# Softmax in an early-fusion transformer kernel: one exponential per head and image, with bias and sum on ScalarE, and a power moved on GpSimd

### What is the reference?

```python
h = tok(x); h = concatenate([h, txt])                       # (32, 69, 256)
n = layernorm(h)
q, k, v = n @ Wq, n @ Wk, n @ Wv                            # 16 heads of 64
scores = einsum('bqhd,bkhd->bhqk', q, k) / 8 + position_bias
probs = softmax(scores)                                     # over 69 keys
h = h + einsum('bhqk,bkhd->bqhd', probs, v) @ Wo
n = layernorm(h)
h = h + top-2 mixture of 8 experts: (silu(n @ Wu) * (n @ Wv)) @ Wo, weighted by softmax of the top two logits
```

### What was edited?

The exponential of a pair becomes eight of 69x69, one for each head and image, each with -SCALE times the maximum as bias and its sum over keys written by ScalarE. GpSimd's subtraction and VectorE's sum go away; VectorE multiplies the maxima by -SCALE in an instruction of its own. In body 1, round 0, GpSimd's power of the norm comes after the second multiplication instead of between the two. In round 2, where no patch tile is left (body 6), the next q and k jobs move ahead of the first transposes; in the last body one job of the output projection moves behind them. The split of `Wtok` moves from body 1 (rounds 2, 3) to body 2 (rounds 1, 2).

```diff
@@ -85,10 +85,12 @@
         parts = (qk0 + qk1, [], [])
     elif r == 2 and k < 0:
         parts = (v + woa[:1] + xf + woa[1:], qk0 + qk1, vback)
+    elif r == 2 and tok:
+        parts = (v + wT + up[3] + xf + woa, qk0 + qk1, vback)
     elif r == 2 and b < LAST:
-        parts = (v + wT + up[3] + xf + (woa if tok else woa[:1]), qk0 + qk1, vback)
+        parts = (v + wT + up[3] + xf + woa[:1] + qk0, qk1, vback)
     elif r == 2:
-        parts = (v + wT + up[3] + vback + woa, [], [])
+        parts = (v + wT + up[3] + vback + woa[:1], woa[1:], [])
     elif b < 0:
         parts = (qk0 + v + qk1 + tok, vback, [])
     elif b == 0:
@@ -211,6 +213,7 @@
         mx = [sb(f"mx{i}", [S, 2 * GB]) for i in range(2)]
         sm = [sb(f"sm{i}", [S, 2 * GB]) for i in range(2)]
         rc = [sb(f"rc{i}", [S, 2 * GB]) for i in range(2)]
+        top_score = sb("top_score", [S, 2 * GB])
         PT = [sb(f"PT{i}", [S, 2, COLS]) for i in range(2)]
         ctxT = pair_of("ctxT", [P, PAIRS, COLS])
 
@@ -267,9 +270,8 @@
         dense_done, side_a = sem("dense_done"), sem("side_a")
         taken = [sem(f"bank{i}_taken") for i in range(BANKS)]
 
-        scores_done, scores_summed, max_ready, shifted, exp_done, sum_ready, recip_ready, probs_ready = map(
-            sem, ("scores_done", "scores_summed", "max_ready", "shifted", "exp_done", "sum_ready", "recip_ready",
-                  "probs_ready"))
+        scores_done, scores_summed, max_found, max_ready, exp_done, recip_ready, probs_ready = map(
+            sem, ("scores_done", "scores_summed", "max_found", "max_ready", "exp_done", "recip_ready", "probs_ready"))
         probsT_done, probsT_ready, ctx_hi = map(sem, ("probsT_done", "probsT_ready", "ctx_hi"))
 
         x_hi_ready, x_split, Wtok_hi, Wtok_split = map(sem, ("x_hi_ready", "x_split", "Wtok_hi", "Wtok_split"))
@@ -794,9 +796,14 @@
                 act.copy(sT[0][:, t, :], act_f[:, t, :]).then_inc(s_hi, 1)
 
             def exp(m):
-                act.wait_ge(shifted, m + 1)
+
+                act.wait_ge(max_ready, m + 1)
+                at_least(act, recip_ready, m - 1)
                 pr = prob[m % 2]
-                act.activation(pr[:], pr[:], ACT.Exp, scale=SCALE).then_inc(exp_done, 1)
+                for i in range(2 * GB):
+                    last = act.activation(pr[:, i, :], pr[:, i, :], ACT.Exp, bias=mx[m % 2][:, i:i + 1], scale=SCALE,
+                                          accum_out=sm[m % 2][:, i:i + 1])
+                last.then_inc(exp_done, 1)
 
             def context_high_part(m):
                 context_done(act, m)
@@ -933,8 +940,8 @@
                         act.wait_ge(x_loaded[0], 16 * (b + 3))
                         act.wait_ge(dense_done, Job("tok", b + 2, 0).number + 1)
                         act.copy(x_parts[0][:], xt[0][:]).then_inc(x_hi_ready, 1)
-                    if b == 1 and r in (2, 3):
-                        half = slice(3 * (r - 2), 3 * (r - 2) + 3)
+                    if b == 2 and r in (1, 2):
+                        half = slice(3 * (r - 1), 3 * (r - 1) + 3)
                         act.copy(Wtok_parts[0][:, half, :], Wtok[:, half, :]).then_inc(Wtok_hi, 1)
                     if (b, r) == (0, 3):
                         act.wait_ge(gate_const, 16)
@@ -1197,17 +1204,18 @@
                                   bias[:, 2 * p:2 * p + 2, :].unsqueeze(2).to_broadcast((S, 2, GB, S)),
                                   ALU.add).then_inc(scores_summed, 1)
                 dve.wait_ge(scores_summed, m + 1)
-                dve.tensor_reduce(mx[m % 2][:], prob[m % 2][:], AX.X, ALU.max).then_inc(max_ready, 1)
+                at_least(dve, exp_done, m - 1)
+                dve.tensor_reduce(top_score[:], prob[m % 2][:], AX.X, ALU.max).then_inc(max_found, 1)
+                dve.wait_ge(max_found, m + 1)
+                dve.tensor_scalar(mx[m % 2][:], top_score[:], -SCALE, None, ALU.mult).then_inc(max_ready, 1)
 
             def context_low_part(m):
                 dve.wait_ge(ctx_hi, m + 1)
                 job = Job("ctx", *divmod(m, PAIRS))
                 lo_part(ctxT[1][:, m % PAIRS, :], psD[:, job.bank, 0:COLS], ctxT[0][:, m % PAIRS, :]).then_inc(taken[job.bank], 1)
 
-            def keys_summed(m):
+            def sums_inverted(m):
                 dve.wait_ge(exp_done, m + 1)
-                dve.tensor_reduce(sm[m % 2][:], prob[m % 2][:], AX.X, ALU.add).then_inc(sum_ready, 1)
-                dve.wait_ge(sum_ready, m + 1)
                 dve.reciprocal(rc[m % 2][:], sm[m % 2][:]).then_inc(recip_ready, 1)
 
             def front_rows(out, rows, i):
@@ -1279,13 +1287,13 @@
                     if r == 1 and b + 1 < GROUPS:
                         front_stats(b + 1, (b + 2,))
                     if r == 0 and b < 2:
-                        keys_summed(ahead[0])
+                        sums_inverted(ahead[0])
                         if back:
                             dense("aback", b - 1, 0)
                             dense("aback", b - 1, 1)
                         else:
                             piece(split[0])
-                        keys_summed(ahead[1])
+                        sums_inverted(ahead[1])
                         if back:
                             back_stats(b - 1)
                             piece(split[0])
...
@@ -1392,9 +1400,9 @@
                             for i in split[1:]:
                                 piece(i)
                             dense("wob", b, 1)
-                    if b == 1 and r in (2, 3):
-                        half = slice(3 * (r - 2), 3 * (r - 2) + 3)
-                        dve.wait_ge(Wtok_hi, r - 1)
+                    if b == 2 and r in (1, 2):
+                        half = slice(3 * (r - 1), 3 * (r - 1) + 3)
+                        dve.wait_ge(Wtok_hi, r)
                         lo_part(Wtok_parts[1][:, half, :], Wtok[:, half, :], Wtok_parts[0][:, half, :]).then_inc(Wtok_split, 1)
                     if (b, r) == (0, 3):
                         dve.wait_ge(gate_hi, 1)
@@ -1421,12 +1429,6 @@
             def low_part(g, t):
                 pool.wait_ge(s_hi, g * FT + t + 1)
                 pool.tensor_tensor(sT[1][:, t, :], act_f[:, t, :], sT[0][:, t, :].bitcast(F32), ALU.subtract).then_inc(s_lo, 1)
-
-            def shifted_scores(m):
-                pr = prob[m % 2]
-                pool.wait_ge(max_ready, m + 1)
-                pool.tensor_tensor(pr[:], pr[:], mx[m % 2][:].unsqueeze(2).to_broadcast((S, 2 * GB, S)),
-                                   ALU.subtract).then_inc(shifted, 1)
 
             def normal_probs(m):
                 pr = prob[m % 2]
@@ -1483,13 +1485,11 @@
                     if b < 0 and r == 3:
                         pool.wait_ge(piece_split, 3)
                         add_bias(b + 3)
-                    for p in ahead:
-                        shifted_scores(p)
                     if r == 1 and b + 1 < GROUPS:
                         power("front", b + 1)
                     if ahead:
                         normal_probs(ahead[0])
-                    if back and r == 0:
+                    if b >= 2 and r == 0:
                         power("back", b - 1)
                     if back and r == 1:
                         gating(b - 1, 0)
@@ -1497,6 +1497,8 @@
                         low_part(b - 1, 0)
                     if ahead:
                         normal_probs(ahead[1])
+                    if (b, r) == (1, 0):
+                        power("back", b - 1)
                     if back and r == 3:
                         low_part(b - 1, 1)
                     if back and r == 1:
```

### Where does the old version spend its time?

How to read it: one execution, slowest core, us unless ns; L and a number is a source line. 1 busy time by engine, 2 the same in 40 slices (tenths; PEclk the granted TensorE clock), 3 DMA queues, 4 the chain that set the end, 5 groups by cost and what they waited for, 6 DMA issues and landing times.

```text
span 502.4 us, 13793 instructions
## 1 busy us (share of the span) xinstructions
PE 487.6 (97%) x5488; PEld 468.3 (93%) x5488; DVE 365.6 (73%) x813; ACT 292.2 (58%) x704; POOL 233.6 (46%) x240
## 2 busy tenths in 40 slices
PE   8999999899999999999999999999999999999995
PEld 6898899799999999999999999999999999999985
DVE  2777866858587986879577985879587885668573
ACT  3167567447656665566656665566655575656642
POOL 3356533434364553635464553636464454534522
PEclk9999999979999999999999999999999999999999
DMA  5445104100201120101201210101200101001100
GB/s 200 155 136 181 51 23 118 44 2 3 57 14 40 58 57 4 54 17 42 57 4 51 59 43 16 54 14 46 57 1 12 58 23 26 1 17 33 48 23 24
DMA packets 17005, 24.16 MB, mean 48 GB/s; under 512 B 1715, under 2 KB 13326, under 8 KB 16910
## 3 DMA queue, kind: packets, MB, share of 16 engines
q1 hardware_dynamic: 16696, 22.82, 16.0%
q10 hardware_dynamic: 246, 0.46, 0.3%
HBM read 19.74 MB, written 4.58 MB: 48 GB/s over the span
## 4 chain that ended last, share of the span: by engine, by line
PE 85%; DVE 5%; ACT 3%; POOL 3%; issue 2%; DVEq 0%; POOLq 0%; ACTq 0%
PE psD L479 18%; PE psD L481 16%; PE psD L480 16%; PE psD L619 7%; PE psP L601 7%; PE psP L608 6%; PE psD L529 5%; PE psD L505 3%; POOL prob L1434 1%; PE psD L625 1%; PE psD L589 1%; DVE prob L1195 1%; PE psD L510 1%; ACT V L762 1%; PE psD L555 1%
## 5 line engine op out<-in xcount | busy, mean ns | idle before, releaser
L1428 POOL TENSOR_TENSOR prob<-prob,mx 69x552 f32<-69x552 f32 x64 | 71.7, 1120 | 163.1 <-DVE mx L1200 163.1
L479 PE MATMUL psD<-XT_hi,Wqkv_hi 128*128 128x276 f32 x384 | 117.0, 305 | 0.2 <-DVE XT_lo L947 0.2
L481 PE MATMUL psD<-XT_hi,Wqkv_lo 128*128 128x276 f32 x384 | 112.2, 292 | 0.0
L480 PE MATMUL psD<-XT_lo,Wqkv_hi 128*128 128x276 f32 x384 | 111.4, 290 | 0.0
L1434 POOL TENSOR_TENSOR prob<-prob,rc 69x552 f32<-69x552 f32 x64 | 77.5, 1216 | 29.7 <-DVE rc L1211 29.5
L479 PEld LDWEIGHTS psD<-XT_hi,Wqkv_hi 128*128 128x128 f32 x384 | 72.8, 190 | 3.0 <-issue 0.4
L480 PEld LDWEIGHTS psD<-XT_lo,Wqkv_hi 128*128 128x128 f32 x384 | 73.0, 190 | 0.0
L481 PEld LDWEIGHTS psD<-XT_hi,Wqkv_lo 128*128 128x128 f32 x384 | 72.7, 189 | 0.0
L1195 DVE TENSOR_TENSOR prob<-psP,bias 69x552 f32<-69x552 f32 x64 | 46.2, 723 | 32.1 <-PE psP L601 31.8
L804 ACT CAST ctxT_hi<-psD 128x276 fp32r<-128x276 f32 x64 | 24.9, 389 | 46.0 <-PE psD L619 42.9
L1209 DVE TENSOR_REDUCE sm<-prob 69x8 f32<-69x552 f32 x64 | 45.6, 713 | 4.8 <-ACT prob L799 4.3
(11 more groups left out here) (221 smaller groups left out, 1190.0 us busy)
## 6 DMA issues: line engine op xcount, KB each, us to landing
gate_rows<-spread SPq DMA_DIRECT2D x14, 276.0 KB, 4.3
xt<-xp SPq DMA_DIRECT2D x9, 384.0 KB, 4.1
out<-gate_rows SPq DMA_DIRECT2D x7, 276.0 KB
stage<-wqkv SPq DMA_DIRECT2D x5, 384.0 KB, 3.4
h_res<-h SPq DMA_DIRECT2D x4, 276.0 KB
xt<-h SPq DMA_DIRECT2D x4, 276.0 KB
pos_rows<-posx SPq DMA_DIRECT2D x8, 128.0 KB, 4.0
text<-txt SPq DMA_DIRECT2D x8, 128.0 KB, 4.3
```

The source lines that it names most:

```text
L479: pe.matmul(out_ap, w[0], x[0], start=first, stop=False)
L480: pe.matmul(out_ap, w[0], x[1], start=False, stop=False)
L481: return pe.matmul(out_ap, w[1], x[0], start=False, stop=last)
L1428: pool.tensor_tensor(pr[:], pr[:], mx[m % 2][:].unsqueeze(2).to_broadcast((S, 2 * GB, S)), ALU.subtract).then_inc(shifted, 1)
```

### How long did it take before?

| | |
|---|---|
| median of 3 executions | 500.92 us (500.87, 500.92, 504.03) |
| profiled execution, its span | 504.12 us, 502.4 us |
| busy, of the span | PE 487.6 us (97%), DVE 365.6 (73%), ACT 292.2 (58%), POOL 233.6 (46%) |
| granted TensorE clock in 40 slices, tenths | 9999999979999999999999999999999999999999 |
| chain that ended last | PE 85%, DVE 5%, ACT 3%, POOL 3% |
| L1195 DVE add of the bias, L1200 DVE maximum | 723 ns, 724 ns, 64 times each |
| L1428 POOL subtraction | 1120 ns, 64 times |
| L799 ACT exponential, 69x552 | 665 ns, 64 times |
| L1209 DVE sum over keys | 713 ns, 64 times |
| L1434 POOL multiplication | 1216 ns, 64 times |

### What was expected?

The prediction took TensorE to bound the kernel. From 500.9 us it took off 2.2 us for the removed wait and added 1 us for small waits: 499.7 us, range 495.5 to 508.

### Faster or slower?

The edit cost 12.6% of the run time.

| | before | after |
|---|---|---|
| median | 500.89 us (6 executions) | 563.39 us (6 executions) |
| ratio | | 1.126, interval 1.121 to 1.130 |
| profiled execution, its span | 504.12 us, 502.4 us | 565.54 us, 563.8 us |
| TensorE busy | 487.6 us (97%) | 505.5 us (90%) |

The account below looks back on a forecast made before the run.

Parts of the forecast that it names:

- TensorE sets the time, and the change matters where TensorE waits: Whole kernel: TensorE is busy all 60 us from 300 to 360 us; the change pays or costs only through its waits.
- The moved power gives 2.2 us, and most executions have no clock loss: Body 1: moving GpSimd's power removes a TensorE wait, -2.2 us at most; fast runs have the wait without most clock loss.
- Eight small exponentials take 1.6 to 2.4 us: ScalarE's softmax, each pair: 0.2 to 0.3 us per small exponential, 1.6 to 2.4 us for eight, replacing one of 0.67 us.
- A block of 2 us just fits between evictions, +1 us for small waits: ScalarE's PSUM evictions: 0.76 us apart, four banks give about 3 us, so a 2 us block fits; +1 us allowed.
- Total load: ScalarE over the whole kernel: 64 pairs add 60 to 110 us to its 292, still under TensorE's 488.
- The strongest way to the other side: Rounds with up-projections: sums make eight take 3 us, banks return late, about 2 us for each of seven groups: near 513 us.

### Why was the prediction wrong?

The prediction said 499.7 us, between 495.5 and 508; the changed kernel took 563.4 us.

**The main cause.** ScalarE's softmax work takes 2.7 us for each pair of heads, 0.57 us before, and that delays the evictions that give TensorE its PSUM banks back. That ScalarE's longer work is the cause is shown: with the old softmax and the new order of jobs the kernel took 496.2 us; with six idle small exponentials added behind each large one, a block of 2.6 us in all, and 0.3 us of waits of TensorE for probabilities, it took 559.3 us; the changed kernel takes 563.4 us. That the delay acts through the banks is read from TensorE's waits: those for ScalarE grew from 1.3 to 36.5 us, the longest sums for its copies of vT (12.8 us), gT (7.3 us) and Q (6.7 us), and its idle time grew by 43.5 us in all. Steps from the kernel before to the changed one, each a kernel of its own:

```
step                                                      us    difference
kernel before                                          500.1
new order of the jobs only                             496.2        -3.9
+ eight exponentials with bias, sum on VectorE         520.6       +24.4
+ sum over keys from ScalarE (= the change)            563.4       +42.8
```

The steps hold in this order only: with six idle exponentials in each block the old order of jobs took 558.5 us and the new one 559.3 us, so the 3.9 us are no gain any more where the blocks are long.

**TensorE sets the time, and the change matters where TensorE waits: right.** Before the change it was busy for all of its time in the middle of the kernel. Of the 61.4 us by which the profiled span grew, 43.5 us are its idle time, and 17.9 us are longer busy time for the same matmuls, about 11 of them the clock by an estimate from the mean granted clocks (0.991 and 0.972).

**The moved power gives 2.2 us, and most executions have no clock loss: the wait right, the clock wrong.** The new order alone gave 3.9 us (0.2 to 1.1% of the kernel), the other moved jobs included, and the 2.21 us wait is gone. In the profiled execution before, the granted clock was at 0.50 for about 7 us behind that wait. The prediction took the 3.2 us by which this execution was longer than the quickest as the price of the clock. The recorded clocks say otherwise: of the 16 executions of the kernel before with a recorded clock, five had a mean granted clock of 0.998 and took 497.6 to 498.6 us, and eleven had 0.988 to 0.993 and took 500.1 to 504.1 us. So most had the loss, of about 2 us, and against the five without it the new order (496.2 us) gains about 2 us, the wait. The profiled execution's extra time lay mostly elsewhere: its first addition of the bias started at 29.8 us, and at 26.1 us in the profiled execution with the new order alone, whose program is the same up to there.

**Eight small exponentials take 1.6 to 2.4 us: the step that failed first.** They take 2.7 us. Each exponential with a bias from memory starts the next instruction 0.245 us later, inside the estimate of 0.2 to 0.3 us. What the sum of the prediction left out is that the sum over keys is read by a second instruction, 192 ns long and 0.09 us from start to start. An extra cost of the sum was named as the way to a slower kernel, and given too little weight. The page "ScalarE: Activation LUTs" of the Trainium skill, section "What ACT_TABLE_LOAD costs", gives an activation with a bias from memory as 280 ns + 0.833 ns a column, with 93 ns overlapped back to back; worked out from that, an estimate for 69 columns is 337 ns and 0.244 us from start to start. The trace agrees (344 ns, 0.245 us).

**A block of 2 us just fits between evictions, +1 us for small waits: the step that cost most.** It doesn't fit. The softmax block (ScalarE's uninterrupted work for one pair) against the time, all with the new order of the jobs; "three idle" and "six idle" are the old softmax with so many small exponentials that nobody reads behind each large one:

```
block, us    0.57    1.6 (three idle)    1.96 (sum on VectorE)    2.6 (six idle)    2.7 (the change)
time, us    496.2    510.7               520.6                    559.3             563.4
loss, us        0     14.5                24.4                     63.1              67.2
```

The third column also has VectorE and GpSimd differ; it lies between its neighbours all the same. The first microsecond costs 14 us, the second about 49. Counting banks against the spacing of evictions (four banks, 0.76 us apart, 3 us) took each block as if it stood alone before free banks. In the third round of body 5 two blocks follow with only two evictions between, 5.94 us in all against 2.06 us before, and that round alone lost 3.8 us. Against the profiled execution with the new order alone, bodies 0, 1 and 6 lost 12.9, 10.5 and 10.1 us, and bodies 2 to 5 between 6.3 and 7.4 us. In bodies 0 and 1 ScalarE also splits weights; why these three lost most was not tested.

**Total load said nothing.** The prediction took comfort from ScalarE at 292 us plus 60 to 110, still under TensorE's 488. It is at 417 of 564 us after the change, 74%, and yet sets the pace, because it stands in TensorE's loop of banks in a fixed order with others.

**The clock added to the waits, but little in a steady body.** In the changed kernel's third round of body 5 a wait of 1.31 us was followed by over 3 us at a granted 0.50, by which 1.7 us of full clock were missing. In body 3 the same wait was followed by no fall, and the round took 17.44 instead of 18.23 us: the net cost was 0.8 us, since a TensorE at full speed waited 0.6 us more for ScalarE. So the estimate of 11 us for the whole kernel need not be 11 us of its time; what the clock cost in all was not separated by a run.

**The strongest way to the other side: right mechanism, wrong size.** That the sum costs ScalarE extra, eight take 3 us and banks come back late is what happened; its price of 2 us for each of seven groups, 513 us, was far low. Body 5 alone lost 7.4 us, and body 0 lost 12.9 us.

**What stays open.** With the blocks of the changed kernel cut into parts of three, three and two from the third image group on, an eviction between them, the kernel took 571.7 us. In body 5 the second and third rounds got back 0.9 and 1.9 us, and the fourth lost 2.8 us; there VectorE stood 4.26 us for the sums before it freed a bank that TensorE waited 1.3 us for. How the loss divides between banks held behind a block and work that comes late for others isn't settled.

### What carries over to other kernels?

A helper engine that evicts PSUM for a full TensorE has no free time to be filled by its average: at 59% busy, one more microsecond for each block cost 14 us and two cost 63 us over 64 blocks in this kernel. Before work is moved to it, price the instruction with all that it brings, here a read of the accumulator behind each sum, times the number of pieces. One instruction over the whole tile, with the subtraction of the maximum and the sum on engines that have slack, was better by 67 us than eight that save those two.

### What did the runs show of the hardware?

- An activation with accumulator output is two instructions on ScalarE: 69 columns with a bias from memory 344 ns, the read 192 ns; start to start 0.245 us without the read and 0.336 us with it.
- Splitting a 69x552 exponential (665 ns, 0.57 us start to start) into eight of 69x69 with a bias makes 1.96 us, 3.4 times as long for the same elements.
- After a wait of TensorE of 1.31 us the granted clock went to 0.50 for over 3 us in one body, and stayed at 1.00 behind the same wait in another; after one of 2.21 us it went to 0.50 for about 7 us.
- The half clock cost less than it took away where TensorE also waits for another engine: 1.7 us of full clock were missing in one round, and it was 0.8 us longer than the same round at full clock.
